# A Perceiver block on eight cores: a fourth key tile turned on chip, first transfers reordered, a weight sum moved, and the bias of two FFN blocks added by TensorE

**Profile.** The page is one execution under the profiler, slowest core; times in us unless marked ns, Lnnn a source line. Parts: engine busy times, 40 slices in busy tenths (PEclk is TensorE's granted clock), DMA queues, the critical chain, the costliest instruction groups (busy, mean ns, idle before and its releaser), DMA issues.

```text
span 123.2 us, 2088 instructions; the slowest of 8 cores (118.4 to 123.2 us)
## 1 busy us (share of the span) xinstructions
PE 104.1 (85%) x725; PEld 72.1 (59%) x725; DVE 46.8 (38%) x115; ACT 44.5 (36%) x77; POOL 21.0 (17%) x21
## 2 busy tenths in 40 slices
PE   3965998799959999499959999859799959995891
PEld 4936992294414523164549964559695757594680
DVE  0320200072330242230530247219749572898702
ACT  0042020051222031001230646643979974743510
POOL 5104000000000000000050000003991026960000
PEclk9999998888899999999999988888999999999769
DMA  2699999999999999999999999999993000000002
GB/s 61 129 277 250 341 351 317 333 353 322 313 360 319 354 338 239 331 409 345 314 333 349 333 330 335 341 343 343 314 351 144 5 0 3 0 0 0 5 0 85
DMA packets 5583, 29.77 MB, mean 242 GB/s; under 512 B 755, under 2 KB 1395, under 8 KB 3142
## 3 DMA queue, kind: packets, MB, share of 16 engines
q1 hardware_dynamic: 5574, 29.65, 73.6%
HBM read 29.38 MB, written 0.26 MB: 241 GB/s over the span
## 4 chain that ended last, share of the span: by engine, by line
PE 31%; DMA 25%; SPq 14%; issue 12%; DVE 7%; ACT 6%; POOL 0%; DVEq 0%; ACTq 0%; POOLq 0%
DMA val_area<-in_vals 25%; SPq L232 14%; PE psum L334 5%; PE psum L607 4%; PE psum L492 3%; PE psum L362 3%; ACT val_area L655 3%; PE psum L470 3%; PE psum L424 2%; PE psum L348 2%; PE psum L354 1%; DVE wv_area L966 1%; PE psum L329 1%; DVE small L970 1%; PE psum L592 1%
## 5 line engine op out<-in xcount | busy, mean ns | idle before, releaser
L362 PE MATMUL psum<-ones 128*128 128x128 f32 x136 | 19.5, 300 | 1.9 <-POOL ones L290 1.9
L362 PEld LDWEIGHTS psum<-ones 128*128 128x128 f32 x136 | 18.4, 213 | 3.9 <-issue 3.6
L384 PE MATMUL psum<-key_area,v_t 128*64 128x384 f32 (+2 forms) x64 | 13.3, 555 | 1.2 <-DMA key_area<-in_keys 1.2
L298 POOL TENSOR_TENSOR small<-small 128x1 f32<-128x1 f32 x3 | 1.8, 585 | 59.5 <-DVE small L777 59.5
L304 POOL TENSOR_SCALAR key_area<-key_area,small 128x2048 int16<-128x2048 f32 x4 | 7.8, 1973 | 20.4 <-DVE small L911 20.4
L655 ACT ACTIVATE key_area<-key_area 128x2048 bf16<-128x2048 f32 x4 | 7.6, 1910 | 7.9 <-DMA key_area<-in_w 7.9
L384 PEld LDWEIGHTS psum<-key_area,v_t 128*64 128x64 f32 x64 | 4.9, 146 | 7.7 <-issue 7.1
L655 ACT ACTIVATE val_area<-val_area 128x1024 bf16<-128x1024 f32 (+1 forms) x6 | 8.1, 1342 | 0.4
L424 PE MATMUL psum<-val_area,probs_t_even 128*64 128x512 f32 x28 | 6.4, 597 | 1.7 <-DMA val_area<-in_vals 1.5
L787 DVE TENSOR_REDUCE small<-psum 128x1 f32<-128x384 f32 (+2 forms) x4 | 2.3, 574 | 12.2 <-PE psum L384 12.2
L424 PE MATMUL psum<-val_area,probs_t_odd 128*64 128x512 f32 (+1 forms) x24 | 5.6, 599 | 1.6 <-DMA val_area<-in_vals 1.6
(11 more groups left out here) (162 smaller groups left out, 169.3 us busy)
## 6 DMA issues: line engine op xcount, KB each, us to landing
key_area<-in_w SPq DMA_DIRECT2D x4, 1024.0 KB, 26.5
val_area<-in_w SPq DMA_DIRECT2D x4, 1024.0 KB, 34.6
key_area<-in_keys SPq DMA_DIRECT2D x4, 768.0 KB, 19.6
val_area<-in_vals SPq DMA_DIRECT2D x2, 1536.0 KB, 29.7
key_area<-in_keys SPq DMA_DIRECT2D x2, 1024.0 KB, 14.4
key_area<-in_keys SPq DMA_DIRECT2D x2, 642.0 KB, 24.5
weight_a<-in_wq SPq DMA_DIRECT2D x2, 512.0 KB, 6.4
weight_b<-in_wk SPq DMA_DIRECT2D x2, 512.0 KB, 9.9
```

What stands on the lines that cost most here:

```text
L362: nc.tensor.matmul(bank[:, 0:P], of[:, :], of[:, :], start=True, stop=True)
L384: mm = nc.tensor.matmul(banks[c % 2][b * T:(b + 1) * T, 0:KEYS[c]], v_t[:, kc, b * T:(b + 1) * T], key(c, kc, b), start=(kc == 0), stop=(k ...
```

**Timings so far.**

- time, median of three: 125.76 us
- profiled execution: 124.74 us
- its span, slowest core: 123.2 us (cores 118.4 to 123.2)
- PE busy: 104.1 us (85%)
- DVE, ACT, POOL busy: 46.8, 44.5, 21.0 us
- DMA: 29.77 MB, mean 242 GB/s
- granted TensorE clock, median of each die: 0.975, 0.945

**Reference program.**

```python
def bitlinear(x, W, b):
    w_scale = jnp.clip(jnp.mean(jnp.abs(W)), EPS, None)
    Wq = _ste(W, jnp.clip(jnp.round(W / w_scale), -1.0, 1.0) * w_scale)
    x_scale = jnp.clip(jnp.max(jnp.abs(x), axis=-1, keepdims=True), EPS, None)
    xq = _ste(x, jnp.clip(jnp.round(x * (QB / x_scale)), -QB - 1.0, QB) * (x_scale / QB))
    return jnp.einsum('bnd,hd->bnh', xq, Wq) + b
...
x = x + xattn(layernorm(x), ctx, ctx)       # softmax(q k^T / sqrt(512)) v
x = x + attn(layernorm(x))                  # qkv, latent projections, rope, causal softmax, cproj
x = x + ffn(layernorm(x))                   # bitlinear(gelu(bitlinear(x, W1, b1)), W2, b2)
```

**Patch.** The constant `TURNED_TILES` goes from 3 to 4, so that the whole first chunk of values is made on chip and its transfer falls away. The two halves of wq and wk and the small columns are loaded ahead of the rows. The query product is done in halves. ScalarE runs one small Exp first. `weight_mean(0)` and the last absolute sum of W1 are placed later. The bias of hidden blocks 2 and 3 is put into PSUM by TensorE, as a diagonal matrix times a scaled bias row, and GELU reads PSUM with a scale. `weight_mean(1)` and one `between_ones` also move.

```diff
-TURNED_TILES = 3
+TURNED_TILES = 4
...
+            for n in range(2):
+                load(weight_a[:, n * 2 * D:(n + 1) * 2 * D], wq_in[n], f"wq_in{n}")
+            load(small[:, 0:NCOLS], cols_in, "cols_in")
+            for n in range(2):
+                load(weight_b[:, n * 2 * D:(n + 1) * 2 * D], wk_in[n], f"wk_in{n}")
             sp.wait_ge(sem("rows_zero"), 1)
             load(rows[0:len(ROWS), :], rows_in, "rows_in")
...
-            for c in range(NCH):
+            for c in range(1, NCH):
                 whole = whole_tiles(c)
...
GpSimd, after weight_whole(0, part):
+            pool.wait_ge(sem("b1_in"), 16)
+            at = b1_row[:, 2 * D:4 * D]
+            nc.gpsimd.tensor_scalar(at, at, w_inv[0], QB, ALU.mult, ALU.mult).then_inc(sem("b1_rate"), 1)
             rsqrt(2)
...
TensorE:
-            pe.wait_ge(sem("rows_in"), 16)
-            spread_row("bv")
+            keep_warm(4, banks[6])
             pe.wait_ge(sem("wq_in0"), 16)
-            pe.wait_ge(sem("wq_in1"), 16)
-            pe.wait_ge(sem("turned0"), 1)
-            for h in range(2):
-                turned_product(banks[Q_BANKS[h]], wq_t, turned, range(2 * h, 2 * h + 2)).then_inc(sem("q"), 1)
+            halves_product(Q_BANKS, wq_t, turned, "turned0", "q", "wq_in1")
...
             pe.wait_ge(sem("qf_out"), 1)
-            weight_mean(0)
             pe.wait_ge(sem("k_rope"), 1)
...
                 mm.then_inc(sem("att"), 1)
+            weight_mean(0)
             values_product(1)
...
-            keep_warm(14, banks[7])
-            weight_mean(1)
-            keep_warm(6, banks[7])
+            keep_warm(18, banks[7])
+            def bias_over_scale(n):
+                nc.tensor.matmul(banks[HID_BANKS[n]], scale_diag, b1_row[:, n * D:(n + 1) * D], start=True, stop=False)
+            pe.wait_ge(sem("b1_rate"), 1)
+            pe.wait_ge(sem("scale_diag"), 1)
+            bias_over_scale(3)
             pe.wait_ge(sem("ident_b"), 1)
-            pe.wait_ge(sem("tern0"), KC)
-            pe.wait_ge(sem("w_scale"), 2)
             pe.wait_ge(sem("xq"), 1)
...
-            keep_warm(3, banks[6])
+            weight_mean(1)
+            bias_over_scale(2)
+            pe.wait_ge(sem("tern0"), KC)
             pe.wait_ge(sem("xqt_out"), 1)
...
ScalarE:
+            act.wait_ge(sem("half"), 1)
+            nc.scalar.activation(exp_table, half, ACT.Exp)
             act.wait_ge(sem("xnt"), 1)
-            copy(flat(turned), banks[7]).then_inc(sem("turned0"), 1)
-            row_out("bv")
+            for h in range(2):
+                r = slice(h * D // 2, (h + 1) * D // 2)
+                copy(flat(turned)[:, r], banks[7][:, r]).then_inc(sem("turned0"), 1)
...
-            weight_abs(0, 3, 3 * F, F)
             act.wait_ge(sem("qf"), 1)
             nc.scalar.activation(flat(qf_t), banks[1], ACT.Identity, bias=given("wqkb")).then_inc(sem("qf_out"), 1)
             vt_out(0)
+            weight_abs(0, 3, 3 * F, F)
...
-            for n in range(KC):
+            for n in range(2):
                 act.wait_ge(sem("hid_out"), n + 1)
                 part = hidden[:, n * D:(n + 1) * D]
                 nc.scalar.activation(part, part, ACT.Gelu).then_inc(sem("gelu"), 1)
+            act.wait_ge(sem("x_sc"), 1)
+            for n in range(2, KC):
+                act.wait_ge(sem("hid"), n + 1)
+                nc.scalar.activation(hidden[:, n * D:(n + 1) * D], banks[HID_BANKS[n]], ACT.Gelu, scale=x_sc).then_inc(sem("gelu"), 1)
...
VectorE:
+            rated = marked(vec.tensor_scalar(x_rs, x_rec, QB, rstd, ALU.mult, ALU.mult))
+            vec.tensor_scalar(scale_diag, ident[:, :], x_rec, None, ALU.mult).then_inc(sem("scale_diag"), 1)
...
             hid_out(0)
             hid_out(1)
-            hid_max(0)
-            hid_out(2)
-            hid_out(3)
-            hid_max(1)
-            between_ones(1, 0)
-            for n in range(2, KC):
+            for n in range(KC):
                 last = hid_max(n)
...
                 vec.tensor_scalar(hq[:, r], h_whole[:, r], QB, None, ALU.min).then_inc(sem("hq"), 1)
+                if n == 1:
+                    between_ones(1, 0)
```

More of the change, by code:

```diff
@@ L166, in build @@
         w_step = [take(), take()]
-        gelu_table, y2_bias = take(), take()
+        gelu_table, exp_table, y2_bias = take(), take(), take()
         wq_t = weight_a[:, :].rearrange("p (k n) -> p k n", k=KC)
@@ L187, in build @@
         hq_t = weight_a[:, F // 2:F].bitcast(BF16).rearrange("p (k q) -> p k q", q=P)
+        scale_diag = xb[:, 0:P]
         y_t, x1n, x1n_t, ya_t, y2_t, x2n = turned, xn, turned, k_t, q_t, xn
@@ L196, in build @@
         TURN_BANKS = (2, 3, 4)
-        ROW_BANKS = (0, 6, 5)
-        Q_BANKS, QK_BANKS = (5, 4), (6, 7, 2, 3)
+        ROW_BANKS = (4, 6, 5)
+        Q_BANKS, QK_BANKS, DOT_BANK = (2, 3, 4, 5), (0, 1, 6, 7), 5
         Q_LAT_BANKS, K_LAT_BANKS, ATT_T_BANKS = (4, 5), (7, 0), (0, 1)
@@ L414, in mix_values @@
                     pe.wait_ge(sem("vals_dve"), (u + 1) // 2)
-                pe.wait_ge(sem(f"vals_in{c}"), 16)
+                if whole_tiles(c):
+                    pe.wait_ge(sem(f"vals_in{c}"), 16)
                 if c >= 2:
@@ L444, in _ @@
             for k in range(KC):
-                mm = nc.tensor.matmul(banks[Q_BANKS[0]][:, 0:1], q_t[:, k, :], given("bk")[:, k:k + 1], start=(k == 0), stop=(k == KC - 1))
+                mm = nc.tensor.matmul(banks[DOT_BANK][:, 0:1], q_t[:, k, :], given("bk")[:, k:k + 1], start=(k == 0), stop=(k == KC - 1))
             mm.then_inc(sem("c_dot"), 1)
+            pe.wait_ge(sem("rows_in"), 16)
+            spread_row("bv")
+            score(0)
             pe.wait_ge(sem("row_out"), 1)
-            score(0)
             turn_keys(0)
@@ L533, in _ @@
             turn_att(0)
+            pe.wait_ge(sem("w_scale"), 1)
             turn_att(1)
@@ L582, in _ @@
             mm.then_inc(sem("xqt"), 1)
-            keep_warm(3, banks[6])
+            weight_mean(1)
+            bias_over_scale(2)
+            pe.wait_ge(sem("tern0"), KC)
             pe.wait_ge(sem("xqt_out"), 1)
             for n in range(KC):
-                product(banks[HID_BANKS[n]], lambda k: xq_t[:, k, :], lambda k: w1_t[:, k, n * D:(n + 1) * D]).then_inc(sem("hid"), 1)
+                for k in range(KC):
+                    mm = nc.tensor.matmul(banks[HID_BANKS[n]], xq_t[:, k, :], w1_t[:, k, n * D:(n + 1) * D],
+                                          start=(n < 2 and k == 0), stop=(k == KC - 1))
+                mm.then_inc(sem("hid"), 1)
             def turn_quarter(n):
@@ L593, in turn_quarter @@
                 mm.then_inc(sem("hqt"), 1)
-            keep_warm(20, banks[4])
+            keep_warm(16, banks[4])
             turn_quarter(0)
@@ L664, in _ @@
                 copy(v_t[:, 2 * h:2 * h + 2, :], psum[:, first:first + 2, 0:P]).then_inc(sem("qk_out"), 1)
+            row_out("bv")
             mine = [u for u in units_of(0) if on_act(u)]
@@ L836, in _ @@
                 ks = slice(2 * h, 2 * h + 2)
-                vec.tensor_tensor(q_t[:, ks, :], banks[Q_BANKS[h]][:, 2 * h * P:(2 * h + 2) * P].rearrange("p (k q) -> p k q", q=P),
+                vec.tensor_tensor(q_t[:, ks, :], psum[:, Q_BANKS[2 * h]:Q_BANKS[2 * h] + 2, 0:P],
                                   over_rows(given("bq")[:, ks], P), ALU.add).then_inc(sem("q_out"), 1)
             dve.wait_ge(sem("c_dot"), 1)
-            step(vec.tensor_copy(c_dot, banks[Q_BANKS[0]][:, 0:1]))
+            step(vec.tensor_copy(c_dot, banks[DOT_BANK][:, 0:1]))
             row_max(0)
@@ L901, in _ @@
             peaks = [head_peak[:, n * 2 * KC:(n + 1) * 2 * KC].rearrange("p (g m) -> p g m", g=2) for n in range(2)]
[L902 to L905, removed]
+            dve.wait_ge(sem("dve_step"), att_max(0))
             att_shift(0)
-            dve.wait_ge(sem("dve_step"), summed)
-            scaled = marked(vec.tensor_scalar(w_total[0], w_total[0], 1.0 / (D * F), EPS, ALU.mult, ALU.max))
             peaked = att_max(1)
-            dve.wait_ge(sem("dve_step"), scaled)
-            vec.reciprocal(w_inv[0], w_total[0]).then_inc(sem("w_scale"), 1)
             dve.wait_ge(sem("dve_step"), peaked)
             att_shift(1)
+            dve.wait_ge(sem("w_sum"), 1)
+            step(vec.tensor_reduce(w_total[0], banks[MEAN_BANKS[0]][:, 0:KC], AX_X, ALU.add))
+            step(vec.tensor_scalar(w_total[0], w_total[0], 1.0 / (D * F), EPS, ALU.mult, ALU.max))
+            vec.reciprocal(w_inv[0], w_total[0]).then_inc(sem("w_scale"), 1)
             vec.tensor_scalar(w_step[0], w_total[0], 1.0 / QB, None, ALU.mult).then_inc(sem("w_step0"), 1)
@@ L946, in _ @@
             step(vec.reciprocal(x_rec, x_am))
-            step(vec.tensor_scalar(x_rs, x_rec, QB, rstd, ALU.mult, ALU.mult))
+            rated = marked(vec.tensor_scalar(x_rs, x_rec, QB, rstd, ALU.mult, ALU.mult))
+            vec.tensor_scalar(scale_diag, ident[:, :], x_rec, None, ALU.mult).then_inc(sem("scale_diag"), 1)
```

(5 more changed lines are left out.)

**Predicted.** Three stretches bound the kernel: transfers until 51 us, the W1 absolute sum ahead of qf_t's eviction from 77 to 86 us, and the FFN. 1.7 + 0.8 + 0.3 + 2.0 = 4.8 us off 125.76 gives 121.0 us, range 118.8 to 123.2.

**Effect.** Run time went down by 3.8%.

The changed kernel took 119.41 us (median of four runs, 119.04 to 119.73); beside it the kernel before took 125.08 us (median of four). The ratio is 0.962 with a 95% interval of 0.957 to 0.968, so about 4.7 us less. Run again on a second chip, it took 119.02 us (median of five) against 124.38 us, ratio 0.955 (0.947 to 0.962).

The account below looks back on a forecast made before the run.

Parts of the forecast that it names:

- The main cause: Until 51 us: transfers bound the kernel; dropping one 512 KB tile from the stream saves an estimated 1.5 us.
- The second cause: In the FFN: 0.3 us from x_q to the hidden product, and 2.0 us beyond it from GELU and maxima.
- Transfers: Until 51 us: one 512 KB tile fewer and weights loaded 0.8 us earlier take off 1.7 us.
- The eight added transposes: Until 51 us, on PE: they take 1.2 us, which fits into waits that fall away.
- The weight sum: From 77 to 86 us: attention products begin earlier, most of 1.9 us returns as a TensorE wait; 0.8 us gained.
- From x2 to the hidden product: FFN: x_q's transposes no longer wait for W2's scale, but bias products stand in PE's queue; 0.3 us gained.
- its strongest way to a slower time: Third layer norm: GpSimd's rate after late b1 delays rstd by one microsecond or more; near 126 us; slower 0.02.
- FP32 bias products: FFN, PE's queue: two products of about 0.9 us each, one ahead of the hidden product.
- GELU and the maxima: FFN: two 0.7 us evictions and the clamp leave VectorE's stretch, maxima end near 109.2 not 111.54; 2.0 us gained.
- the removed clamp: FFN, VectorE: the 1.05 us ternary clamp leaves the stretch ahead of the maximum, within the 2.0 us.
- The moved clamp: FFN: it delays the third and fourth quarters by 1.05 us, which TensorE's own work covers.

**Why the prediction was right, and where it was not.**

The prediction was 121.0 us, the time is 119.41 us, inside the range of 118.8 to 123.2. The main cause was named: the kernel runs behind one long stream of transfers, and 512 KB less in it moves everything behind it: b1, the last load, lands at 93.5 us on the median core against 95.8 before. With the transfer of the fourth value tile put back alone the ratio to the kernel before goes from 0.962 (0.957 to 0.968) to 0.981 (0.969 to 0.992), every core waits 3.4 to 4.8 us for value tiles again, and the kernel takes 1.7 us more than the changed kernel with only its start (the order of the first loads, the query product in halves, the early Exp) put back, which ran on the same chip and by its ratio of 0.962 stands for the whole change. The second cause was named too: the FFN part added alone to the kernel before takes 1.7 us off it (0.9 to 2.4). The terms fared unequally. Below, x2 is the sum that the third layer norm reads, x_q its 8-bit form, h the hidden activations of the FFN.

- **Transfers, 1.7 us forecast.** Right in size. The last value product ends 2.0 us earlier on the median core, and the wait for value tiles (1.53 and 1.57 us before) is gone on the slowest core; on the second chip all cores still wait 1.3 to 2.8 us for them. The eight added transposes did fit into waits. The reordered start shows no gain clear of the noise: with it put back alone the ratio is 0.962 (0.954 to 0.970), beside 0.962 and 0.955 of the whole change, as a TensorE that is spared a wait for wq (2.3 us on one core) waits for value tiles instead. The Trainium skill, in "HBM Reference", section "Specifications (TRN2)", gives about 358 GB/s per core when both cores of a pair stream; the changed kernel's slowest core moved 336 GB/s on average from 6 to 88 us (single slices 236 to 406), somewhat below that figure, so the trace agrees.

- **The weight sum, 0.8 us forecast.** ScalarE's last absolute sum of W1 and TensorE's sum over partitions went behind the eviction of qf_t and behind the attention products that read it. Right in size, and that partly by luck: put back alone the old place costs 0.9 us beside a kernel of the same chip, but by another path than forecast. The prediction had 1.9 us won at the attention products and most of it lost again as a wait ahead of the value products. TensorE does wait there, 0.86 us. But with the sum put back the attention products start 3.1 us later, and 2.6 us of that are left behind the value products, 2.1 us at x2, 1.3 us at x_q and 1.4 us at the result: little comes back where it was expected, and 0.7 us further on, between x2 and x_q, at the wait for b1 (next item). The 3.1 us also show what the prediction kept apart: with the sum at its old place the eviction of qf_t waits for the last part of W1 to land, and TensorE, which comes there earlier now, waits 3.4 to 4.1 us for it instead of 0.4 to 1.8. From the last value product to the attention products it then takes 28.3 us instead of 27.0, so that 1.3 of the 2.0 us won at the values would have been lost there. On the profiled core a low clock took part of it too: the three value products took 4.75 us there, where a core of the kernel before took 2.94 us.

- **From x2 to the hidden product, 0.3 us gain forecast. This step failed on every core that has to wait for b1.** The prediction had the sentence that would have corrected it, as its strongest way to a slower time: GpSimd computes a rate from b1 ahead of the rstd of the third layer norm, and b1 is the last load. That happens. The step from x2 to x_q took 4.8 us before. It takes 5.1 us where nothing waits for b1, as on all cores of a kernel with b1 loaded ahead of W2; in the changed kernel it is 5.1 us on five cores, 5.2 to 5.9 us on three, and 5.8 to 7.5 us on all cores of a second chip, where they come to it earlier; there the chain of the slowest core is 30% DMA of b1. The transposes that no longer wait for W2's scale then win 0.5 us. So from x2 to VectorE's first addition of a bias to the hidden product the kernel before takes 8.35 us on every core, and the changed kernel 8.15 us on five cores, the slowest among them, which is close to the forecast, 8.3 us on one, and 8.8 and 8.95 us on two. On the second chip it takes 8.9 to 13.7 us, as behind the wait TensorE goes on at a low clock on three cores, and its FP32 bias products take 2.05 us each instead of 1.10 (0.9 was taken).

- **GELU and the maxima, 2.0 us forecast.** Right: from VectorE's first bias to the scale of h the median core takes 5.0 us against 7.0. That the removed clamp is worth so much was understated. With the clamp alone put back ahead of the last two maxima the kernel takes 3.1 us more: on four cores, the slowest among them, it then runs beside GpSimd's rounding and takes up to 2.41 us instead of 0.68, and on three of these TensorE, after an idle time of 2.4 to 2.7 us, goes on at a low clock (0.52 on the slowest). On the four others the clamp costs nothing. Not all of the 3.1 us need be its own: the stretch ahead of it, from x2 to the first bias, took 11.0 us on the median core there and 9.3 us in the changed kernel on the same chip.

- **Behind the scale of h, nothing forecast.** Missed: from the scale to the first clipped quarter it takes 1.78 us against 1.06, so 0.7 us is given back. VectorE's two scalings take 1.60 us instead of 0.88, because they now come early enough to meet GpSimd's addition of b2, which before ran beside the maxima. On the second chip the cores where the two don't overlap take 0.88 us, those where they do 1.60 us. The moved clamp behind them costs nothing, as forecast: from the first clipped quarter to the result it is 5.3 us on all cores of the changed kernel and on six of the kernel before.

- **The last stretch of the slowest cores, nothing forecast.** Missed as well. On the two slowest cores of the kernel before, 5 and 7, the time from the first clipped quarter to the result is 7.0 and 6.9 us instead of 5.3. TensorE's granted clock fell there behind the stretch in which it waited for the maxima. On core 5 (us, busy of PE, PEld, DVE, ACT, POOL, clock, DMA share, GB/s):

```profile
112.00:114.00 2.00, 0.63 (x9) 0.52 (x10) 2.00 (x8) 1.42 (x4) 0.00 (x0) 1.00 0.00 0
114.00:118.00 4.00, 4.00 (x26) 3.11 (x27) 1.39 (x4) 1.19 (x3) 0.00 (x0) 0.57 0.02 4
```

Ahead of its first work on the clipped quarters TensorE is idle for 1.5 us, on all eight cores, and on these two the clock falls. In the changed kernel it is 1.1 us or less, and on none of sixteen cores on two chips does it fall. With the FFN part alone put back the idle time is 1.6 us and the clock falls on one core of eight, the slowest. So part of what the FFN part is worth to the slowest core is 1.5 us of clock, which no term of the prediction had.

On the median core the profiles give 2.0 us at the values, 0.5 more by x2, nothing more by the first bias, 2.0 at the scale of h, less 0.7: 3.7 us. The timed ratio says 4.7 us. The time is that of the slowest core, and the 1.5 us of the last item would cover the difference; in executions without a profile it can't be seen. On the second chip the change is worth 5.6 us by the ratio.

The parts don't add up. The FFN part taken out of the changed kernel costs 0.4 to 1.3 us by the ratios on two chips, less than the 1.7 us it brings alone. The intervals overlap, but a reason is seen: taking it out also takes away the wait for b1, and x2 to x_q is 5.0 us again.

**What to carry to other kernels.**

A kernel that follows one stream of transfers is shortened by bytes taken out of the stream; reordering its first loads mostly moved a wait here. Where such a stream is met again further on, as by the sum of W1 here, the time won before can be lost there. When an operation on the last thing to land is put into an engine's list, all that stands behind it in that list gets the same gate, and the gate bites harder the more the rest is sped up. Before moving an operation of VectorE, look at what GpSimd does at the new place: here a clamp of 0.68 us took up to 2.41 us, and the kernel with it 3.1 us more.

**What the runs showed of the hardware.**

VectorE and GpSimd held each other up in whole pieces. The two scalings (128x512, FP32 in, int16 out) took 0.88 us alone and 1.60 us wherever GpSimd's 1.27 us addition had begun ahead of them and was still running. Second chip, a core with overlap, then the slowest core, without:

```profile
105.94 1.27 POOL L327 TENSOR_TENSOR x<-x,b_row 128x512 f32<-128x512 f32 x1
...
106.29 1.60 DVE L1002 TENSOR_SCALAR weight_a<-wv_area,small 128x512 int16<-128x512 f32 x2
```
```profile
107.66 1.27 POOL L327 TENSOR_TENSOR x<-x,b_row 128x512 f32<-128x512 f32 x1
...
109.55 0.88 DVE L1002 TENSOR_SCALAR weight_a<-wv_area,small 128x512 int16<-128x512 f32 x2
```

GpSimd's time is the same in both; VectorE, which came second, pays. It goes the other way too: behind a clamp that had begun first the addition took 1.70 us. The Trainium skill, in "SBUF — State Buffer", section "SBUF: two separate sides", calls the port pair that the two share an exclusive lock, held for a whole instruction by whichever starts first, if VectorE's instruction is in a two-port mode or reads two inputs from SBUF. Both these rows and the clamp of 2.41 us (128x2048, int16 in, BF16 out) agree with it. The maxima, reductions of FP32, took 1.87 us for three beside GpSimd's rounding and 1.27 us for two while GpSimd was idle, so they were not held up.

TensorE also slowed in steps. In the changed kernel's profile the granted clock from 76 to 84 us was 0.81 on cores 0 and 3 and 1.00 on core 7, while all three were busy throughout from 80 us; the 24 matmuls (the pieces of the three value products) took 4.75 us on core 1 after the change, where the clock was 0.60 from 80 to 84 us, and 2.94 us on core 3 before it. The page of core 1 shows tenths of 8, 8, 8, 5 and 7 from 70 to 85 us. What sets off that drop is left open.
